# A WKV recurrence on one core: 64 scans replaced by three chunks of 12 tokens with sums over lags

**Profiler page.** How to read it: one execution, slowest core, us unless ns; L and a number is a source line. 1 busy time by engine, 2 the same in 40 slices (tenths; PEclk the granted TensorE clock), 3 DMA queues, 4 the chain that set the end, 5 groups by cost and what they waited for, 6 DMA issues and landing times. The chain is left out here.

```text
span 1164.8 us, 17414 instructions
## 1 busy us (share of the span) xinstructions
PE 1009.8 (87%) x6795; PEld 890.6 (76%) x6795; DVE 629.3 (54%) x915; ACT 275.2 (24%) x456; POOL 353.9 (30%) x265
## 2 busy tenths in 40 slices
PE   8989766666698699999969879695799999999997
PEld 6845454554467699998959568584799999999997
DVE  1641579999955511111032079516476767666764
ACT  0331200000022121111113368311332333233321
POOL 0023544444400245444310057303132323232320
PEclk9786979999987799999988979687799999999999
DMA  7000000000001999999620000100341414232311
GB/s 289 12 1 0 15 22 1 1 0 0 1 24 46 351 330 315 312 338 321 191 55 1 1 3 1 55 1 1 117 138 69 137 71 135 69 137 72 134 42 42
DMA packets 23049, 112.04 MB, mean 96 GB/s; under 512 B 4534, under 2 KB 12406, under 8 KB 17112
## 3 DMA queue, kind: packets, MB, share of 16 engines
q0 software_dynamic: 8880, 62.40, 15.6%
q1 hardware_dynamic: 14120, 48.96, 12.2%
HBM read 103.81 MB, written 7.53 MB: 96 GB/s over the span
## 5 line engine op out<-in xcount | busy, mean ns | idle before, releaser
L573 PE MATMUL py<-rs,red 128*128 128x296 f32 x256 | 85.7, 461 | 54.2 <-POOL rs L648 45.3
L623 DVE TENSOR_TENSOR_SCAN state<-w,kv 128x592 f32<-128x592 f32 x64 | 125.9, 1969 | 0.0
L1479 PE MATMUL moe_pu<-hi,moe_whi 128*128 128x392 f32 (+1 forms) x408 | 107.5, 345 | 4.7 <-DVE moe_wlo L1537 4.7
L648 POOL TENSOR_TENSOR rs<-state,r 128x576 f32<-128x576 f32 x64 | 79.4, 1243 | 96.8 <-PE py L573 74.6
L1479 PE MATMUL moe_pu<-hi,moe_wlo 128*128 128x392 f32 (+1 forms) x408 | 107.2, 344 | 0.0
L1479 PE MATMUL moe_pu<-lo,moe_whi 128*128 128x392 f32 (+1 forms) x408 | 107.1, 344 | 0.0
L573 PEld LDWEIGHTS py<-rs,red 128*128 128x128 f32 x256 | 46.8, 202 | 77.7 <-POOL rs L648 58.9
L1302 DVE TENSOR_SCALAR moe_yb<-moe_ps,row_gates 128x256 f32<-128x256 f32 x26 | 12.6, 484 | 161.0 <-PE moe_ps L1225 161.0
L1213 PE MATMUL moe_ps<-moe_xt,moe_wt_area 128*128 128x128 f32 x832 | 99.2, 279 | 0.0
L1213 PEld LDWEIGHTS moe_ps<-moe_xt,moe_wt_area 128*128 128x128 f32 x832 | 97.2, 196 | 0.1
L1445 POOL CAST moe_whi<-raw 128x1536 fp32r<-128x1536 f32 x16 | 23.5, 1469 | 232.2 <-PE moe_pd L1492 212.1
(11 more groups left out here) (305 smaller groups left out, 1870.4 us busy)
## 6 DMA issues: line engine op xcount, KB each, us to landing
moe_spread<-gate_rows SPq DMA_DIRECT2D x17, 1184.0 KB, 6.5
raw<-in_moe SPq DMA_DIRECT2D x17, 768.0 KB, 7.8
x_rows<-raw SPq DMA_DIRECT2D x5, 256.0 KB, 2.2
moe_wt_area<-sums SPq DMA_DIRECT2D x5, 256.0 KB, 4.1
red<-in_red SPq DMA_DIRECT2D x1, 1024.0 KB, 10.3
sel_r<-in_sel POOLq DMA_DIRECT2D x1, 1024.0 KB, 5.6
raw<-in_wqkv SPq DMA_DIRECT2D x1, 1024.0 KB, 5.2
r<-in_patches SPq DMA_DIRECT2D x2, 432.0 KB, 4.8
```

What stands on the lines that cost most here:

```text
L573: last = pe.matmul(py[:, q, 0:CH], c.red[:, j, :], rs[j % SLOTS][:, q * CH:(q + 1) * CH], start=(j == 0), stop=(j == HS - 1))
L623: dve.tensor_tensor_scan(state[j % SLOTS][:, :], span(c.w, i), kv[j % SLOTS][:, :], 0.0, op0=ALU.mult, op1=ALU.add).then_inc(scanned, 1)
L648: pool.tensor_tensor(im(rs[j % SLOTS])[:, :, 1:SEQ], im(state[j % SLOTS])[:, :, 0:SEQ - 1], rv[:, :, 1:SEQ], ALU.mult).then_inc(rs_ready, 1)
L1479: last = pe.matmul(pu[j][:, 0:w], up_at(wt[b], k, j), xt[:, k, at], start=(n == 0), stop=(n == 5))
```

**Old kernel.**

| | us |
|---|---|
| median of three runs (lowest, highest) | 1153.54 (1152.29, 1157.72) |
| time of the profiled execution | 1166.53 |
| span in its profile | 1164.8 |
| busy: PE, PEld, DVE, ACT, POOL | 1009.8, 890.6, 629.3, 275.2, 353.9 |
| mean granted TensorE clock | 0.909 of full speed |

**Reference program.**

```python
def _wkv6(r, k, v, w, u):
    wd = jnp.exp(-jnp.exp(w))
    rT, kT, vT, wT = (a.transpose(1, 0, 2, 3) for a in (r, k, v, wd))
    def step(S, ins):
        r_t, k_t, v_t, w_t = ins
        kv = jnp.einsum('bhi,bhj->bhij', k_t, v_t)
        y_t = jnp.einsum('bhi,bhij->bhj', r_t, S + u[None, :, :, None] * kv)
        return (w_t[..., None] * S + kv, y_t)
    S0 = jnp.zeros((r.shape[0], H, HS, HS), r.dtype)
    _, ys = jax.lax.scan(step, S0, (rT, kT, vT, wT))
    return ys.transpose(1, 0, 2, 3)
```

**Change tried.**

`phase_scan` is replaced by `phase_wkv`. Token 0 of an image and three chunks of 12 tokens are told apart. Within a chunk, for each lag d from 1 to 11, VectorE multiplies r, faded over d-1 steps (`carry`), by k of d tokens before; TensorE sums the product over each head and spreads the sum (one matmul with `head_ones`); VectorE multiplies by v of d tokens before and adds to y. The work of a lag is cut into pieces, 27 in all; the last one stands for token 0 seen by the first chunk. Across chunks, v and the faded k are turned to tokens on partitions by transposes, TensorE forms the states at the two chunk bounds as outer products over tokens (`outer`, 32 batches of four matmuls), ScalarE (three of four batches, in eight strips) or VectorE (one of four) keeps the blocks on the diagonal, TensorE applies the states as the moving operand to faded r (`apply`), and the result goes through ScalarE, a transpose (`turn_y`) and VectorE (`add_state`) into y. The tables `sel` and `red` go; `phase_tokens` keeps v whole in place of its two parts. Five of the six state buffers lie in the area `raw_all`.

```diff
-                for f, dst in ((1, c.k), (2, None), (3, c.r)):
+                for f, dst in ((1, c.k), (2, c.v), (3, c.r)):
                     for s in S2:
                         act.wait_ge(proj_ready, f * STREAMS + s + 1)
-                        out = vf[s][:, :, :] if dst is None else dst[:, :, at[s]]
-                        if f == 2:
-                            act.activation(c.hi[:, :, at[s]], c.ps[s][:, :, 0:CH], ACT.Copy).then_inc(v_hi_done, 1)
-                        act.activation(out, c.ps[s][:, :, 0:CH], ACT.Copy).then_inc(evacuated, 1)
+                        act.activation(dst[:, :, at[s]], c.ps[s][:, :, 0:CH], ACT.Copy).then_inc(evacuated, 1)
...
-                    pool.tensor_tensor(c.lo[:, :, at[s]], vf[s][:, :, :],
-                                       c.hi[:, :, at[s]].bitcast(F32), ALU.subtract).then_inc(v_lo_done, 1)
...
-def phase_scan(nc, c):
...
+def phase_wkv(nc, c):
+    LEN, CHUNKS_T = 12, 3
+    ROWS = KH * IMAGES
+    HALF = ROWS // 2
+    BLK = 32
+    GROUPS = HALF // 4
+    BATCHES = 2 * GROUPS * 2
+    APPLY_LAG, TURN_LAG = 3, 2
+    EARLY = 6
+    YGROUP = 8
+    QB, AB, ZB = 3, 2, 2
+    MBUF = 6
+    HEADS_P = P // HS
...
+        spare = c.raw_all[:, 2 * RAW - 5 * 4 * P:2 * RAW].rearrange("p (i b n) -> p i b n", b=4, n=P)
+        state = [spare[:, i] for i in range(5)] + [sb("state5", [P, 4, P])]
+        pa = [ctx.enter_context(nc.psum_tensor(f"wkv_pa{i}", [P, 1024], F32)) for i in range(AB)]
+        po = [ctx.enter_context(nc.psum_tensor(f"wkv_po{i}", [P, 512], F32)) for i in range(2)]
+        py, py_t = (ctx.enter_context(nc.psum_tensor(f"wkv_{name}", [P, 4, P], F32)) for name in ("py", "py_t"))
...
+        both = [slice(0, HALF), slice(HALF, ROWS)]
+        pieces = [(1, both[h], slice(i, i + 1)) for i in range(CHUNKS_T) for h in range(2)]
+        pieces += [(d, both[h], slice(0, CHUNKS_T)) for d in range(2, LEN) for h in range(2)]
+        pieces += [(LEN, slice(0, ROWS), slice(0, 1))]
+        NP = len(pieces)
+        size = lambda n: (pieces[n][2].stop - pieces[n][2].start) * (pieces[n][1].stop - pieces[n][1].start) * width(n)
+        width = lambda n: LEN - pieces[n][0] if pieces[n][0] < LEN else LEN
...
+        due = lambda slot: EARLY + (slot + 1) * (NP - EARLY) // (BATCHES + APPLY_LAG)
+        STATE_GROUPS = BATCHES // YGROUP
+        turn_y_slot = lambda group: min(YGROUP * (group + 1) - 1 + APPLY_LAG + TURN_LAG, BATCHES + APPLY_LAG - 1)
+        state_after = [due(turn_y_slot(group)) for group in range(STATE_GROUPS)]
+        by_vector = lambda i: i % 4 == 3
...
+                def turn(n):
+                    if n < GROUPS:
+                        g, source = n, v_pad
+                        pe.wait_ge(v_copied, 1)
+                    else:
+                        g, source = (n - GROUPS) // 2, keys[(n - GROUPS) % 2]
+                        pe.wait_ge(keys_ready, 1)
+                    if n >= 4:
+                        pe.wait_ge(turned_done, n // 2 - 1)
+                    for half in range(2):
+                        last = pe.transpose(po[n // 2 % 2][:, (n % 2) * C + half * P:(n % 2) * C + (half + 1) * P],
+                                            source[:, half * HALF + 4 * g:half * HALF + 4 * g + 4, :].rearrange("p r x -> p (r x)"), c.ident_p[:, :])
+                    if n % 2:
+                        last.then_inc(turned, 1)
...
+                def outer(i):
+                    half, gs, bound, b = batch(i)
+                    pe.wait_ge(turned_done, 3 * GROUPS // 2 - (i == 0))
+                    if i >= 2:
+                        wait_masked(i - 2)
+                    rows = slice(BLK * b, BLK * b + (LEN + 1, 2 * LEN + 1)[bound])
+                    for j, g in enumerate(gs):
+                        last = pe.matmul(po[i % 2][:, j * P:(j + 1) * P], keys_t[bound][rows, g, half * P:(half + 1) * P],
+                                         v_t[rows, g, half * P:(half + 1) * P], start=True, stop=True)
+                    last.then_inc(outer_out, 1)
+                def apply(pair):
+                    half, gs, bound, b = batch(2 * pair)
+                    group, first = divmod(pair, YGROUP // 2)
+                    pe.wait_ge(faded_ready, 2)
+                    pe.wait_ge(cleared, 2)
+                    for bound in range(2):
+                        wait_masked(2 * pair + bound)
+                    if first == 0 and group:
+                        pe.wait_ge(y_taken, group)
+                    for j, g in enumerate(gs):
+                        for bound in range(2):
+                            last = pe.matmul(py[BLK * b:BLK * b + 2 * LEN, j, :],
+                                             faded[:, half * HALF + 4 * g + b, 1 + bound:3 + bound, :].rearrange("p c x -> p (c x)"),
+                                             state[(2 * pair + bound) % MBUF][:, j, :], start=(bound == 0), stop=(bound == 1),
+                                             tile_position=(0, BLK * b))
+                    last.then_inc(applied, 1)
+                def turn_y(group):
+                    pe.wait_ge(y_taken, group + 1)
+                    if group:
+                        pe.wait_ge(state_added, group)
+                    for j in range(4):
+                        last = pe.transpose(py_t[:, j, :], y_tok[:, j, :], c.ident_p[:, :])
+                    last.then_inc(y_turned, 1)
+                def head_sums(n):
+                    pe.wait_ge(q_ready, n + 1)
+                    if n >= AB:
+                        pe.wait_ge(z_ready, n - AB + 1)
+                    for at in range(0, size(n), 512):
+                        end = min(size(n), at + 512)
+                        last = pe.matmul(pa[n % AB][:, at:end], c.head_ones[:, :], q[n % QB][:, at:end], start=True, stop=True)
                     last.then_inc(summed, 1)
+                for n in range(GROUPS):
+                    turn(n)
+                head_sums(0)
+                head_sums(1)
+                done = 2
+                for n in range(GROUPS, 3 * GROUPS):
+                    turn(n)
+                    if n % 4 == 3:
+                        head_sums(done)
+                        done += 1
+                for slot in range(BATCHES + APPLY_LAG):
+                    if slot < BATCHES:
+                        outer(slot)
+                    if slot > APPLY_LAG and (slot - APPLY_LAG) % 2:
+                        apply((slot - APPLY_LAG) // 2)
+                    for group in range(STATE_GROUPS):
+                        if turn_y_slot(group) == slot:
+                            turn_y(group)
+                    while done < due(slot):
+                        head_sums(done)
+                        done += 1
...
-                        dve.tensor_tensor_scan(state[j % SLOTS][:, :], span(c.w, i), kv[j % SLOTS][:, :], 0.0,
-                                               op0=ALU.mult, op1=ALU.add).then_inc(scanned, 1)
...
+                def leave(p):
+                    if p == LEN - 1:
+                        dve.memset(left[:, :, :, p], 1.0).then_inc(left_step, 1)
+                        return
+                    dve.wait_ge(left_step, LEN - 1 - p)
+                    dve.tensor_tensor(left[:, :, :, p], left[:, :, :, p + 1],
+                                      w[:, :, 2 + p:2 + p + LEN + 1:LEN], ALU.mult).then_inc(left_step, 1)
...
+                def multiply(n):
+                    d, rows, cs = pieces[n]
+                    if n >= QB:
+                        dve.wait_ge(summed, n - QB + 1)
+                    if d == 1:
+                        source = spans(r, rows, cs, 1, LEN - 1)
...
+                    dve.tensor_tensor(view(q[n % QB], n), source, other, ALU.mult).then_inc(q_ready, 1)
+                def carry(d, h):
...
+                    dve.tensor_tensor(carried[:, rows, :, d + 1:LEN].rearrange("p r c x -> p c r x"), source,
+                                      spans(w, rows, slice(0, CHUNKS_T), 1, LEN - d - 1), ALU.mult).then_inc(r_carried, 1)
+                def times_v(n):
+                    d, rows, cs = pieces[n]
+                    dve.wait_ge(summed, n + 1)
+                    if n >= ZB:
+                        dve.wait_ge(y_added, n - ZB + 1)
...
+                    dve.tensor_tensor(view(z[n % ZB], n), view(pa[n % AB], n), other, ALU.mult).then_inc(z_ready, 1)
+                def add_y(n):
...
+                    dve.tensor_tensor(target, view(z[n % ZB], n), target, ALU.add).then_inc(y_added, 1)
+                def mask(i):
+                    dve.wait_ge(outer_out, i + 1)
+                    if i >= MBUF:
+                        dve.wait_ge(applied, (i - MBUF) // 2 + 1)
+                    dve.tensor_tensor(state[i % MBUF][:, :, :], po[i % 2][:, :].rearrange("p (b n) -> p b n", n=P),
+                                      over_halves(c.head_ones[:, :], 4), ALU.mult).then_inc(masked_dve, 1)
+                def add_state(i, n):
```

(212 more changed lines are left out.)

50 lines of the change are left out of this document (13 added, 37 removed).

**Outcome.** Change in run time: -3.5%.

| | before | after |
|---|---|---|
| median of four runs (lowest, highest), us | 1153.86 (1152.29, 1157.72) | 1113.9 (1109.99, 1119.89) |
| time and span of the profiled execution, us | 1166.53, 1164.8 | 1119.89, 1118.1 |
| recurrence: first instruction of the phase to first matmul of the next, us | 142.3 to 326.1: 183.7 | 130.3 to 271.4: 141.1 |
| mean granted TensorE clock | 0.909 | 0.897 |

The ratio is 0.9653, 95% interval [0.9622, 0.9683]: 40 us less. The two traces differ by 46.7 us, because neither is of a median execution (12.7 us above it before, 6.0 us after).

The account below looks back on a forecast made before the run. The prediction took VectorE to bound the old recurrence and TensorE to be the longer engine after. Start 27, TensorE 86, mask waits 12 and tail 4 sum to 129 us against 183, 54 less: 1100 us, range 1072 to 1138.

Parts of the forecast that it names:

- VectorE is the limit before, 183 us: Old recurrence: VectorE works without a gap on 64 scans and products, GpSimd and TensorE wait; all 183 us go.
- VectorE's new work, about 90 us: New recurrence: lag sums on VectorE take 67 us, with fades, keys, masks and state additions about 90 us.
- TensorE's work: 86 us in the loop: New recurrence: TensorE becomes the longer engine, with 86 us of its work in 35 slots after the start.
- 27 us until the first outer product: Start of the new recurrence: no outer product until v and the decayed keys are turned and copied, put at 27 us.
- ScalarE's strips run beside TensorE, 48 us: New recurrence: ScalarE masks 24 batches in eight strips each, 48 us, beside TensorE and not ahead of it.
- Waits for VectorE's masks, about 12 us: Loop of the new recurrence: TensorE waits for VectorE masks queued behind lag pieces, adding about 12 us.
- The tail, 4 us: End of the new recurrence: the last state addition adds 4 us.
- The way to slower: TensorE at the lower clock: Recurrence: small chained matmuls at lower clock or waiting on every mask; phase 230 us, about 1200 us total; slower 0.08.

**Why the direction was right and the size too large.**

**Main cause.** The recurrence was bound by VectorE's chain of 64 scans and products, and the change replaces it with a phase whose loop is bound by TensorE: 183.7 us become 141.1, and the whole falls by 40 us, from 1153.9 to 1113.9. The forecast was 1100 (1072 to 1138), 54 us less. Step by step:

- *VectorE is the limit before, 183 us.* Right, but with a part left unpriced. Leaving GpSimd's multiplication out of the old kernel cut its scans from 1969 to 1379 ns, its recurrence from 183.7 to 140.3 us and its time to 1115.9 us, close to what the change itself reached. That VectorE was the limit is carried by its scans, which had no idle time ahead of them; GpSimd, which the forecast has waiting for VectorE, waited mostly for TensorE's sums (74.6 of its 96.8 us of idle time). The Trainium skill ("GPSIMD Engine Reference", section 1, Specifications) says that GpSimd shares its SBUF interfaces with VectorE and that they contend for VectorE instructions with two SBUF inputs. The trace agrees: the scan reads two and was slowed by 590 ns, the product with one input in PSUM was not (747 and 751 ns).
- *VectorE's new work, about 90 us.* It was busy 83.7 us in the phase. The rates of 0.96 ns an element and 180 ns an instruction were near: they give 1.10 us for 960 elements, which took 1.15.
- *TensorE's work: 86 us in the loop, at 0.24 us per float32 matmul of 128 columns.* Right at the full clock: with the masks moved ahead in VectorE's order the loop of the same matmuls took 84.3 us at a granted clock of 1.00.
- *27 us until the first outer product.* It took 26.9 us. The forecast had put this figure down without working it out, so the agreement is luck in part; the stretch ran at a mean granted clock of 0.68.
- *ScalarE's strips run beside TensorE, 48 us.* They were busy 42 us, and TensorE waited for ScalarE in the loop for 0.7 us only.
- *Waits for VectorE's masks, about 12 us.* This is the step that was mis-sized. The waits were 10.2 us, near the 12 put down without working, but three of them (4.1, 3.1 and 1.8 us) were each followed by time at half clock, 1.2 in place of 2.4 GHz. From the granted clock of the stretches, 14 us at 0.64, 11 at 0.71 and 16 at 0.69, that is 5.0 + 3.2 + 5.0 = 13 us (an estimate). So the term was 23 us: 84.3 + 10.2 + 13.2 is 107.7, and the loop took 107.6 us. Putting the masks ahead of the lag pieces, with no work taken away, returned 23 us of the recurrence and took the kernel to 1085.1 us. Filling the first three waits with matmuls whose result nobody reads returned 8 us of the recurrence and took it to 1099.6 us, although VectorE's order was as before: the idle time brings down the clock in most of these stretches. The Trainium skill ("TensorE: Matmul & The Clock Gate", Part 1, What's actually happening) puts it as "the default state is throttled, and activity releases the throttle". The loop at 1.00 without waits and the falls behind the three waits agree with it; two falls while the trace has TensorE busy, of 3 us behind the longest filled wait and of 40 us in the run told at the end of this section, do not.
- *The tail, 4 us.* From the last application to the next phase it took 6.7 us: a copy and a transpose of the last state's part, a head sum of 768 columns, a multiply and three additions, with little beside them.
- *The way to slower: TensorE at the lower clock.* It came true in part in the change (13 us). With half of the applications left out it went further: 64 matmuls fewer, a clock of 0.52 for 88 us, a recurrence of 160.5 us and a time of 1134.9 us (one run), still short of the 230 us that the forecast gave for this way.

The sum of the recurrence was forecast at 129 us and came to 141.1; the 12 us between are the clock's 13 and the tail's 2.7, less some 3 us by which waits and loop work fell short of their terms. The 2 us that are left of the 14 lie within the scatter of the runs.

What stays open: why the clock also falls, and does not return, with TensorE busy. With masks moved and half of the applications left out, it fell 30 us after the only wait for a mask, of 1.1 us, and stayed at 0.5 for 40 us; that kernel took 1082.8 us against 1085.1 with all applications, so the smaller count gave nothing clear of the scatter.

**What to carry to other kernels.**

Where two engines hand small buffers to and fro, look at what stands ahead of the hand-over in the queue of the engine that is *not* the limit: VectorE's masks, 0.68 us each, stood behind four operations that they did not need, and moving them within the same turn returned 23 us of the recurrence. When a wait of TensorE is priced, look at the granted clock behind it: here three waits of 1.8 to 4.1 us cost 3 to 5 us more each, and one of 1.1 us cost nothing more. Before a chain on VectorE is rewritten, see whether its mean is far above its least (1969 against 1357 ns for the scan) and what GpSimd does meanwhile. Without that neighbour the old chain ran as fast as the change (1115.9 and 1113.9 us), but the multiplication would have to be done elsewhere, and no run prices that.

**What the runs showed of the hardware.**

- Less TensorE work can take longer: with 64 of its small matmuls left out (one run), the same loop ran at a mean granted clock of 0.61 in place of 0.87 and grew from 107.6 to 126.7 us (first outer product to last application).
- A GpSimd elementwise operation of 1243 ns beside each VectorE scan lengthened the scan by 43% (1379 to 1969 ns) and a VectorE product that reads PSUM not at all (751 and 747 ns).
- The granted clock fell behind waits of TensorE of 1.8 to 4.1 us, not behind one of 1.1 us, and in two runs while TensorE was busy.
- Executions of one kernel spread with the granted clock: with masks moved and half of the applications left out, the four took 1074.6, 1079.8, 1085.7 and 1092.9 us at mean clocks of 0.911, 0.908, 0.902 and 0.896.
